# Products of constants on TensorE in a two-layer macaron network: one at the start becomes 76 spread over two stages

## The chip, the cores and the metric

The kernel runs on all eight cores of one Trainium2 chip. Each core takes two of the sixteen sequences and runs the whole network on them; the cores exchange nothing. A run's time is the device time of the slowest core in microseconds. A profile adds, for one execution, a trace of every instruction of every core; the rows below come from core 4, the slowest of that execution.

## The reference

The input is 16 sequences of 256 tokens of width 128. Six residual layers follow, each on layer-normalised rows:

```python
x = x + 0.5 * L0_ffn(layernorm(x))    # 16 experts, 88 wide, top 2 by softmax
x = x + L0_attn(layernorm(x))         # state-space mixer with a causal convolution of 4 taps
x = x + 0.5 * L0_ffn(layernorm(x))
x = x + 0.5 * L1_ffn(layernorm(x))    # 8 experts and a shared one, 256 wide, top 2 by sigmoid
x = x + L1_attn(layernorm(x))         # 16 heads of 8, rotary, ALiBi, causal softmax
x = x + 0.5 * L1_ffn(layernorm(x))
```

The products are kept near float32 by splitting each operand into a high and a low float16 part and adding three products of the parts.

## The kernel before

**Layers, stages, steps.** A core has two sequences, q = 0 and q = 1. A stage is one layer of one sequence. In the expert layers every expert is computed for every token and then weighted by its gate, which is zero for experts that were not chosen. A stage of the first kind (F0) has 6 steps of two tiles of 128 hidden units, one of the second kind (F1) has 9 steps of one expert each. A step g is: the gate product A (`experts_gate`, three passes of two 128x256 products), the up product U (`experts_up`), the activation on ScalarE (L810), products on VectorE (L1090 the activation by the up product; in F0 also L1109 by the spread gates G that TensorE makes, L1405), a high part on ScalarE (L819), a low part on GpSimd (L660), and the down product on TensorE (`experts_down`, L1423).

**The first layer.** The rows of a sequence are loaded, normalised (VectorE statistics L969, ScalarE L787), transposed on TensorE (`rows`, L1330, called T below) and split. The router's logits (L1347) go through VectorE and GpSimd (L1013 to L1069, L650 to L653) to become gates, which TensorE transposes (L1360), ScalarE copies (L801), and TensorE spreads over the experts (L1405). Between the F0 steps TensorE also multiplies the four taps of the convolution into the input projection (L1445).

**The first attention.** The attention of q = 0 overlaps the last F1 steps of the layer before it, that of q = 1 overlaps the second half of q = 0 and the beginning of the last expert layer. For each sequence: projection (L1316, 12 products of 256 columns), rotation on VectorE (L1253 to L1260), spreading of the heads over 32-row groups (L1552 the constant rows, L1558 the two parts), six score tiles "first0" to "first5" (L1533 the mask, L1537 the products) whose maxima VectorE takes (L1270), the maxima transposed (`maxima_transpose`, L1568 to L1573), six score tiles "second0" to "second5", two exponentials each on ScalarE (L898 and L900), their low part on GpSimd (L725) or, for two of six, on VectorE (L1290), and the weighting of the values (`weighted`, L1642, called pv, 24 products of 9 columns). Two PSUM pairs are shared by all of it in turn (`PAIR_ORDER`): a score tile can only be written when the tile two places before it has been read.

**The order of the work.** Each engine's work is written as tracks: generators that give a planned time from the table `AT` and then issue instructions. `interleave` merges the tracks of an engine by planned time, the lower track first among equals. Planned times set only the order in each engine's queue; the waits on semaphores set the times on the chip. So an instruction that is put into TensorE's order stands in front of everything with a later planned time.

**What TensorE does first.** It waits until GpSimd's fills of constants are done (`zeroed`; one of them sets `gT` to zero) and until the identity matrix is loaded. `FILL_START` (1) products of the identity by the raw rows, float32, 256 columns, stand behind the first transposes and write a PSUM half that nothing reads (`idle_bank`).

Of the kernel before, what the change touches and what calls it, by code (L numbers as in the profile page):

```python
# [24 lines left out]
NSEQ = BATCH // CORES  # L25
P = 128
SEQ = 256
TOK = NSEQ * SEQ
NT = TOK // P
ST = SEQ // P  # L30
# [9 lines left out]
EXPERT_TABLE = {kind: 3 * (k + 1) for kind, k in EXPERT_ROW.items()}  # L40

FILL_START = 1

HEADS, HD, STATE, TAPS = 4, 64, 64, 4
# [18 lines left out]
PER_STAGE = {"F0": (TILES["F0"] + 1) // 2, "F1": E1 + 1}  # L65
# [21 lines left out]
def interleave(*tracks):  # L87

    heads = [[at, k] for k, t in enumerate(tracks) if (at := next(t, None)) is not None]  # L90
    while heads:
        heads.sort()
        at, k = heads[0]
        later = next(tracks[k], None)
        if later is None:
            heads.pop(0)
        else:
            assert later >= at, (k, at, later)
            heads[0][0] = later

def build(nc, io):
    ctx = ExitStack()
    with ctx:
# [60 lines left out]
        x, xn = sb("x", [P, NT, P]), sb("xn", [P, NT, P])  # L165
# [4 lines left out]
        ident, identb = sb("ident", [P, P]), sb("identb", [P, P], BF16)  # L170
# [17 lines left out]
        gparts, gT = sb("gparts", [P, NT, P], BF16), sb("gT", [P, TOK], BF16)  # L188
# [32 lines left out]
        maskq, maskk = sb("maskq", [P, 512], BF16), sb("maskk", [P, 512], BF16)  # L221
# [21 lines left out]
        gate_bank, up_bank, down_half, misc_bank = sets[2][:, 0:512], sets[2][:, 512:1024], bO, bT  # L243
        ring, spread_gates = [sets[0][:, 0:512], sets[0][:, 512:1024], sets[1][:, 0:512]], sets[1][:, 512:1024]
        pair = [sets[0], sets[1]]
        start_bank, idle_bank = ring[0], ring[1]
# [242 lines left out]
        DVE_PLO = [q * NU + n for q in range(NSEQ) for n in (2, 5)]  # L489
        DVE_PHI = []  # L490

        BY_TANH = [10, 11, 42, 43, 44, 45, 46]

        def f0_steps(g):
# [35 lines left out]
        def wait_gate_bank(eng, g):  # L530

            if g - 1 in BY_TANH:
                eng.wait_ge(S["e_swish_ready"], BY_TANH.index(g - 1) + 1)
            elif g:
                eng.wait_ge(S["e_act_ready"], g)
# [374 lines left out]
        def _(dve):  # L910
# [163 lines left out]
            def swished():  # L1074
                for g, st in enumerate(STEPS):
                    if g in BY_TANH:
                        yield AT["v"][g]
# [233 lines left out]
        def _(pe):  # L1311
# [5 lines left out]
                return ins  # L1317

            pe.wait_ge(zeroed, FILLS)
            pe.wait_ge(ident_loaded, 16)  # L1320

            def rows():
                for k, (kind, layer, q) in enumerate(BOUNDS):
                    yield AT["T"][k]
                    pe.wait_ge(S["r_xn_ready"], k + 1)
                    misc_wait(pe, ("rows", k), 0)
                    if k == A_ROWS[1]:
                        pe.wait_ge(S["e_h_ready"], 1 + max(g for g, st in enumerate(STEPS) if st.layer == 3))
                    for n, t in enumerate(seq_tiles(q)):
                        ins = nc.tensor.transpose(misc_of(("rows", k))[:, n * P:(n + 1) * P], xn[:, t, :], ident[:, :])  # L1330
                    ins.then_inc(S["r_xnT_ready"], 1)
                    if k == 0:
                        for _ in range(FILL_START):
                            nc.tensor.matmul(idle_bank[:, 0:SEQ], ident[:, :], x[:, 0:ST, :].rearrange("p t d -> p (t d)"), start=True, stop=True)

            def logits():
                for s, (kind, layer, q) in enumerate(STAGES):
                    yield AT["logits"][s]
                    e = {"F0": E0, "F1": E1}[kind]
                    if kind == "F0" or s == 2 * NSEQ:  # L1340
                        pe.wait_ge(router_lo, 1 if kind == "F0" else 2)
                    misc_wait(pe, ("rows", BOUNDS.index(STAGES[s])), 1)
                    misc_wait(pe, ("logits", s), 0)
                    for t in range(ST):
                        tok = slice(q * SEQ + t * P, q * SEQ + (t + 1) * P)
                        for n, (p, r) in enumerate(PASSES):
                            ins = nc.tensor.matmul(misc_of(("logits", s))[:, t * e:(t + 1) * e], xs[p][:, tok], wrs[kind][:, r, :],  # L1347
                                                   start=t == 0 and n == 0, stop=n == 2, skip_group_check=True)
                    ins.then_inc(S["e_logits_ready"], 1)

            def gates_transposed():
                for s, (kind, layer, q) in enumerate(STAGES):
                    if kind == "F0":
                        yield AT["gatesT"][s]
                        if s == 0:
                            pe.wait_ge(router_loaded, ALL_ROUTER)
                        pe.wait_ge(S["e_parts"], s + 1)
                        misc_wait(pe, ("gatesT", s), 0)
                        for n, t in enumerate(seq_tiles(q)):
                            ins = nc.tensor.transpose(bTb[:, n * P:(n + 1) * P], gparts[:, t, :], identb[:, :])  # L1360
                        ins.then_inc(S["e_gatesT_ready"], 1)
# [12 lines left out]
            def experts_gate():  # L1374
                for g, st in enumerate(STEPS):
                    yield AT["A"][g]
                    if st.i == 0:
                        pe.wait_ge(S["r_xhi_ready"], st.bound + 1)
                    if g in (0, 2):
                        pe.wait_ge(w0lo, g + 1)  # L1380
                    if g == F1_FIRST:
                        pe.wait_ge(w1lo, len(LATE))
                    wait_gate_bank(pe, g)
                    expert_in(g, "w1g", gate_bank, "e_a_ready")

            def experts_up():
                for g, st in enumerate(STEPS):
                    yield AT["U"][g]
                    if g in (0, 2):
                        pe.wait_ge(w0lo, g + 2)  # L1390
                    wait_up_bank(pe, g)
                    expert_in(g, "w1u", up_bank, "e_u_ready")

            def gates_spread():
                for g, st in enumerate(STEPS):
                    if st.kind == "F0":
                        yield AT["G"][g]
                        if g == 0:
                            pe.wait_ge(sel_loaded, 16)
                        if st.i == 0:  # L1400
                            misc_wait(pe, ("gatesT", st.stage), 1)
                        if g:
                            pe.wait_ge(S["e_h_ready"], g)
                        for half, t in enumerate(st.tiles):
                            ins = nc.tensor.matmul(spread_gates[:, half * SEQ:(half + 1) * SEQ], sel[:, t * P:(t + 1) * P], gT[:, seq_cols(st.q)],  # L1405
                                                   start=half == 0, stop=True, skip_group_check=True)
                        ins.then_inc(S["e_g_ready"], 1)

            def experts_down():
                for g, st in enumerate(STEPS):  # L1410
                    yield AT["down"][g]
                    if g in (0, 2):
                        pe.wait_ge(w0lo, 5 + g // 2)
                    if st.kind == "F1" or st.i == 0:
                        wait_down_bank(pe, g)
                    opens, closes = (st.i == 0, st.last) if st.kind == "F0" else (True, True)
                    pe.wait_ge(S["e_hhi_ready"], g + 1)
                    for n, (p, r) in enumerate(PASSES):
                        if n == 2:
                            pe.wait_ge(S["e_hlo_ready"], g + 1)  # L1420
                        for half, tile in enumerate(st.tiles):
                            for t in range(ST):
                                ins = nc.tensor.matmul(down_half[:, t * P:(t + 1) * P], ehh[p][:, g % HHDEEP, half * SEQ + t * P:half * SEQ + (t + 1) * P],  # L1423
                                                       W["w2", st.kind][r][:, tile * P:(tile + 1) * P],
                                                       start=opens and n == 0 and half == 0 and t == 0,
                                                       stop=closes and n == 2 and half == len(st.tiles) - 1, skip_group_check=True)
                    ins.then_inc(S["e_down_ready"], 1)
# [199 lines left out]
            def weighted(q):  # L1627
# [24 lines left out]
                for t in range(ST):  # L1652
                    ins = nc.tensor.matmul(misc_bank[:, SEQ + t * P:SEQ + (t + 1) * P], oTa[:, t * P:(t + 1) * P], wo[:, :], start=True, stop=True)
                ins.then_inc(S["ya_ready"], 1)

            both = range(NSEQ)
            interleave(rows(), logits(), gates_transposed(), experts_gate(), experts_up(), gates_spread(), experts_down(), mixer(),
                       *(values(q) for q in both), *(attention(q) for q in both), *(weighted(q) for q in both))

# [92 lines left out]
```

## Time and profile before

| what | value |
|---|---|
| median of 3 runs | 262.22 us (261.6 to 262.62) |
| the profiled execution | 262.05 us |
| its span on core 4, the slowest | 260.0 us |
| spans of the other cores | 257.5 to 259.7 us |
| busy share of TensorE, VectorE, ScalarE, GpSimd | 84%, 69%, 58%, 52% |
| mean granted TensorE clock, every core | 0.940 or 0.941 |

### The profile page before, as it was taken

The page shows a single profiled execution, that of the slowest core. Times are in us where ns is not written, and L with a number is a line of the kernel's source. Part 1 is how long each engine was busy: PE and PEld are TensorE (multiplying, and loading weights), DVE is VectorE, ACT ScalarE, POOL GpSimd, SP SyncE. Part 2 cuts the span into 40 slices and gives each one's busy share as a digit, 9 for nine tenths or more (in the row PEclk, how much of TensorE's full clock was granted, in tenths as well). Part 3 has the DMA queues.
Part 4 walks back from the last instruction along what each step waited for, and adds up shares of the span by engine and source line. Part 5 has one row for each costly group of instructions (what it writes and reads, how often), then busy time and mean ns, then how long its engine had stood idle before and what let it go on. Part 6 is the DMA issues. An engine that isn't in the chain of part 4 may idle for free.

```text
span 260.0 us, 6356 instructions; the slowest of 8 cores (257.5 to 260.0 us)
## 1 busy us (share of the span) xinstructions
PE 217.4 (84%) x2398; PEld 170.9 (66%) x2398; DVE 178.2 (69%) x536; ACT 150.9 (58%) x258; POOL 134.4 (52%) x148
## 2 busy tenths in 40 slices
PE   0082999999769969979999999885976999999993
PEld 0061767797547748749898788553653477888892
DVE  2246795758648786887867867983167768877753
ACT  3164544899956735546575466258802399965460
POOL 3112534699896226537667463326601067975562
PEclk9998599999959999999999999999579599999999
DMA  5996549300000002200000000000000000000000
GB/s 134 292 349 149 160 146 275 127 0 4 1 0 3 0 0 73 92 3 0 4 4 0 3 3 0 3 0 4 0 3 0 3 0 4 3 4 3 20 3 20
DMA packets 7021, 12.27 MB, mean 47 GB/s; under 512 B 2256, under 2 KB 5072, under 8 KB 6480
## 3 DMA queue, kind: packets, MB, share of 16 engines
q1 hardware_dynamic: 6128, 10.48, 12.9%
q10 hardware_dynamic: 864, 1.40, 2.2%
q8 instruction: 19, 0.31, 0.5%
q14 instruction: 10, 0.08, 0.1%
HBM read 11.61 MB, written 0.26 MB: 46 GB/s over the span
## 4 chain that ended last, share of the span: by engine, by line
PE 48%; DVE 23%; ACT 10%; issue 9%; DMA 3%; DVEq 3%; POOL 2%; SPq 1%; ACTq 0%; POOLq 0%
PE set L1370 20%; PE bO L1423 10%; DVE stage_mem L1270 4%; DMA x<-x_dram 3%; DVE work_mem L1090 3%; PE set L1445 3%; DVEq L918 2%; PE set L1316 2%; DVE x L1138 2%; PE set L1558 2%; PE set L1533 2%; PE set L1405 1%; PE set L1537 1%; ACT work_mem L810 1%; DVE work_mem L1109 1%
## 5 line engine op out<-in xcount | busy, mean ns | idle before, releaser
L660 POOL TENSOR_TENSOR work_mem<-work_mem 128x512 f16<-128x512 f32 (+1 forms) x60 | 68.0, 1137 | 51.0 <-ACT work_mem L819 50.5
L819 ACT ACTIVATE work_mem<-work_mem 128x512 f16<-128x512 f32 (+1 forms) x60 | 36.7, 616 | 31.8 <-DVE work_mem L1090 24.5
L810 ACT ACTIVATE work_mem<-set 128x512 f32<-128x512 f32 (+1 forms) x60 | 34.6, 576 | 23.1 <-PE set L1370 17.6
L1090 DVE TENSOR_TENSOR work_mem<-work_mem,set 128x512 f32<-128x512 f32 (+1 forms) x53 | 35.6, 671 | 15.0 <-PE set L1370 7.5
L1423 PE MATMUL bO<-w2F1hi,work_mem 128*128 128x128 f16 x288 | 27.9, 219 | 1.5 <-DVE x L1138 1.4
L725 POOL TENSOR_TENSOR seq_mem<-work_mem,seq_mem 128x1024 f16<-128x1024 f32 x8 | 17.0, 2130 | 19.6 <-ACT seq_mem L900 19.6
L628 POOL TENSOR_TENSOR rstd<-vpe,neghalf 128x2 f32<-128x2 f32 x12 | 8.8, 732 | 27.2 <-DVE vpe L978 27.2
L1423 PEld LDWEIGHTS bO<-w2F1hi,work_mem 128*128 128x128 f16 x288 | 19.9, 98 | 3.2 <-DVE x L1138 2.1
L1138 DVE SCALAR_TENSOR_TENSOR x<-bO,rgate,x 128x128 f32<-128x128 f32 x64 | 19.3, 344 | 2.5 <-PE bO L1423 2.2
L1109 DVE TENSOR_TENSOR work_mem<-work_mem,set 128x512 f32<-128x512 f32 (+1 forms) x24 | 15.3, 639 | 4.1 <-PE set L1405 3.2
L787 ACT ACTIVATE xn<-x,shift,rstd 128x128 f32<-128x128 f32 x24 | 10.5, 484 | 12.6 <-DVE shift L992 12.6
L1330 PE MATMUL bT<-ident,xn 128*128 128x128 f32 x20 | 4.9, 334 | 14.4 <-ACT xn L787 14.3
L1423 PE MATMUL bO<-w2F0hi,work_mem 128*128 128x128 f16 x176 | 16.4, 219 | 0.7 <-POOL work_mem L660 0.6
L1370 PE MATMUL set<-xhi,w1uF1hi 128*128 128x256 f16 x72 | 14.1, 277 | 1.4 <-DVE work_mem L1090 1.1
L1270 DVE TENSOR_REDUCE stage_mem<-set 128x8 f32<-128x1024 f32 x12 | 14.4, 1218 | 0.7 <-PE set L1537 0.5
L898 ACT ACTIVATE work_mem<-set 128x1024 f32<-128x1024 f32 x12 | 12.4, 1030 | 3.9 <-PE set L1537 3.9
L1370 PE MATMUL set<-xhi,w1gF1hi 128*128 128x256 f16 x72 | 14.0, 277 | 0.1
L1370 PE MATMUL set<-xlo,w1gF1hi 128*128 128x256 f16 x72 | 14.0, 277 | 0.0
L1370 PE MATMUL set<-xhi,w1gF1lo 128*128 128x256 f16 x72 | 14.0, 277 | 0.0
L1423 PE MATMUL bO<-w2F1lo,work_mem 128*128 128x128 f16 x144 | 13.9, 219 | 0.0
L1370 PE MATMUL set<-xhi,w1uF1lo 128*128 128x256 f16 x72 | 13.8, 274 | 0.0
L1370 PE MATMUL set<-xlo,w1uF1hi 128*128 128x256 f16 x72 | 13.7, 273 | 0.0
(259 smaller groups left out, 572.2 us busy)
## 6 DMA issues: line engine op xcount, KB each, us to landing
conv_mem<-convw_dram SPq DMA_DIRECT2D x1, 2304.0 KB, 16.0
stage_mem<-w1g_dram SPq DMA_DIRECT2D x1, 1152.0 KB, 7.5
stage_mem<-w1u_dram SPq DMA_DIRECT2D x1, 1152.0 KB, 11.8
stage_mem<-w_dram SPq DMA_DIRECT2D x1, 1152.0 KB, 14.1
conv_mem<-spreadm_dram SPq DMA_DIRECT2D x1, 512.0 KB, 4.2
stage_mem<-w1g_dram SPq DMA_DIRECT2D x1, 448.0 KB, 11.6
stage_mem<-w_dram ACTq DMA_DIRECT2D x1, 448.0 KB, 12.4
stage_mem<-w1u_dram SPq DMA_DIRECT2D x1, 448.0 KB, 12.5
```

Source lines behind the costliest of these rows:

```text
L660: pool.tensor_tensor(ehh[1][:, g % HHDEEP, 0:w], eh[:, g % HDEEP, 0:w], ehh[0][:, g % HHDEEP, 0:w], ALU.subtract)\
L725: pool.tensor_tensor(plo[:, n % PRING, :], pt[:, n % PTRING, :], phi[:, n % PRING, :], ALU.subtract).then_inc(S["plo_pool"], 1)
L787: ins = act.activation(xn[:, t, :], x[:, t, :], ACT.Identity, scale=rstd[:, t:t + 1], bias=shift[:, t:t + 1])
L810: act.activation(eact[:, g % 2, 0:st.width], gate_bank[:, 0:st.width], func, scale=scale).then_inc(S["e_act_ready"], 1)
L819: act.activation(ehh[0][:, g % HHDEEP, 0:w], eh[:, g % HDEEP, 0:w], ACT.Copy).then_inc(S["e_hhi_ready"], 1)
L898: act.activation(pt[:, n % PTRING, :], src, ACT.Exp, scale=AD ** -0.5)
L1090: return dve.tensor_tensor(dst, act_of(g), up, ALU.mult)
L1109: dve.tensor_tensor(dst, act_of(g), spread_gates[:, 0:st.width], ALU.mult).then_inc(S["e_h_ready"], 1)
L1138: ins = dve.scalar_tensor_tensor(row, down_half[:, t * P:(t + 1) * P], rgate[:, st.stage, t, e:e + 1], row, ALU.mult, ALU.add)
L1270: dve.tensor_reduce(dst, pair_of(q, name)[:, :].rearrange("p (h k) -> p h k", k=P), AX, ALU.max, negate=True)\
L1370: ins = nc.tensor.matmul(dst[:, half * SEQ:(half + 1) * SEQ], W[name, st.kind][p][:, t * P:(t + 1) * P], xs[r][:, tok], start=n == 0 and h ...
L1423: ins = nc.tensor.matmul(down_half[:, t * P:(t + 1) * P], ehh[p][:, g % HHDEEP, half * SEQ + t * P:half * SEQ + (t + 1) * P], W["w2", st.k ...
```

## The change

The one float32 product behind the first transposes goes. In its place TensorE gets three sets of products of 512 columns, of matrices that hold constants, whose results nothing reads:

- at the beginning, ahead of the wait for the identity matrix: 16 products of `gT` by itself, which is still zero then, into `idle_bank`
- in the first layer, by a new track `idle_early`: 2 in front of the first transposes (planned time 8.71), 5 in front of the up product of step 1, 12 in front of the gate product of step 2; also `gT` by `gT`
- in the first attention, by a new track `idle_late`: 2, 3, 7, 2, 2, 3, 9, 4, 3, 4 and 2 products of the bfloat16 identity by the mask `maskq`, into the PSUM half of the gate products (`gate_bank`), which is free from the last F1 step of the layer before on; they wait for that step's activation

The eleven places of `idle_late`, in TensorE's order, and the letters used below: a (2) behind the down product of F1 step 39, b (3) behind the transposed maxima of q = 0, first half, c (7) behind the down product of step 41, d (2) behind pv of tile 0, e (2) behind the transposes of the rows of q = 1, f (3) behind "second5" of q = 0, g (9) behind pv of tile 4, h (4) behind the output projection of q = 0, i (3) and j (4) behind the second and third of the "first" tiles of q = 1, k (2) behind the transposes for the last expert layer of q = 0.

```diff
-FILL_START = 1
+FILL_START = 16
...
+        IDLE_EARLY = [(8.708, 2), (12.248, 5), (14.198, 12)]
+        IDLE_LATE = [(151.948, 2), (153.348, 3), (158.883, 7), (163.443, 2), (165.518, 2), (169.563, 3), (173.723, 9), (179.463, 4),
+                     (181.808, 3), (183.558, 4), (185.908, 2)]
...
             pe.wait_ge(zeroed, FILLS)
+
+            def zero_products(n):
+
+                for _ in range(n):
+                    nc.tensor.matmul(idle_bank[:, :], gT[:, 0:P], gT[:, :], start=True, stop=True)
+
+            zero_products(FILL_START)
             pe.wait_ge(ident_loaded, 16)
+
+            def idle_early():
+                for at, n in IDLE_EARLY:
+                    yield at
+                    zero_products(n)
+
+            def idle_late():
+
+                for at, n in IDLE_LATE:
+                    yield at
+                    wait_gate_bank(pe, NSEQ * (PER_STAGE["F0"] * 2 + PER_STAGE["F1"]))
+                    for _ in range(n):
+                        nc.tensor.matmul(gate_bank, identb[:, :], maskq[:, :], start=True, stop=True)
...
-                    if k == 0:
-                        for _ in range(FILL_START):
-                            nc.tensor.matmul(idle_bank[:, 0:SEQ], ident[:, :], x[:, 0:ST, :].rearrange("p t d -> p (t d)"), start=True, stop=True)
...
-            interleave(rows(), logits(), gates_transposed(), experts_gate(), experts_up(), gates_spread(), experts_down(), mixer(),
+            interleave(idle_early(), idle_late(), rows(), logits(), gates_transposed(), experts_gate(), experts_up(), gates_spread(), experts_down(), mixer(),
                        *(values(q) for q in both), *(attention(q) for q in both), *(weighted(q) for q in both))
```

## Rows read from the trace of the kernel before

**Rows 1.** Spans and granted clock of the cores, the slowest one.

```profile
core 4: 260.0 us, clock 0.941
```

**Rows 2.** The page's 40 slices of 6.5 us, the granted clock in tenths.

```profile
PEclk9998599999959999999999999999579599999999
```

**Rows 3.** Busy time by stretch: from:to, its length, PE, PEld, DVE, ACT, POOL, clock, DMA.

```profile
21.20:24.40 3.20, 0.02 (x1) 0.00 (x0) 3.06 (x8) 0.59 (x1) 1.48 (x4) 1.00 0.59 130
24.40:31.30 6.90, 6.16 (x35) 4.20 (x36) 4.09 (x11) 3.04 (x6) 3.03 (x4) 0.51 0.59 163
...
178.00:181.40 3.40, 1.50 (x35) 1.00 (x28) 0.57 (x3) 2.96 (x5) 2.81 (x3) 1.00 0.03 5
181.40:188.30 6.90, 6.90 (x78) 4.34 (x77) 1.59 (x3) 5.88 (x8) 4.21 (x2) 0.51 0.00 0
188.30:191.70 3.40, 1.45 (x44) 1.34 (x42) 3.40 (x7) 0.60 (x1) 0.00 (x0) 0.99 0.02 5
191.70:195.10 3.40, 3.40 (x38) 2.71 (x39) 1.19 (x3) 0.00 (x0) 0.00 (x0) 0.51 0.00 0
198.50:201.90 3.40, 1.93 (x30) 1.14 (x29) 3.12 (x10) 0.47 (x2) 0.71 (x1) 1.00 0.00 0
201.90:208.80 6.90, 6.76 (x47) 3.35 (x45) 4.78 (x6) 2.47 (x6) 0.00 (x0) 0.51 0.01 2
```

**Rows 4.** Timeline of PE at the start: start, length, instruction, idle before it.

```profile
13.69 0.66 PE L1330 MATMUL bT<-ident,xn 128*128 128x128 f32 x2 [13.69 <-ACT xn L787]
...
20.39 0.39 PE L1370 MATMUL set<-xhi,w1gF0hi 128*128 128x256 f16 x2 [0.90 <-DVE w1gF0lo L929]
...
24.59 0.37 PE L1360 MATMUL bT<-identb,gparts 128*128 128x128 bf16 x2 [3.36 <-issue]
```

**Rows 5.** Timeline of POOL at the start, the last fill.

```profile
1.54 0.66 POOL L609 MEMSET va<- 128x32 f16 x4
```

**Rows 6.** Timeline of DVE, the up product of step 1 used.

```profile
22.30 0.68 DVE L1090 TENSOR_TENSOR work_mem<-work_mem,set 128x512 f32<-128x512 f32 x1
```

**Rows 7.** The chain that ended last, early part: start, length, what.

```profile
14.35 0.85 PE set L1334 x2
...
26.10 1.28 PE set L1370 x6
...
32.47 0.66 PE set L1370 x6
...
34.34 1.94 PE set L1445 x6
```

**Rows 8.** Busy time by stretch, three stretches that another engine fills.

```profile
178.40:185.10 6.70, 5.10 (x76) 3.09 (x76) 1.62 (x3) 6.63 (x9) 4.20 (x3) 0.72 0.00 0
...
26.20:34.30 8.10, 8.10 (x70) 6.37 (x69) 6.91 (x19) 3.46 (x6) 4.13 (x4) 0.69 0.43 127
...
46.50:73.20 26.70, 23.21 (x216) 18.23 (x213) 19.48 (x53) 26.51 (x43) 24.00 (x21) 0.98 0.04 16
```

**Rows 9.** Timeline of PE in the first attention, four of its gaps.

```profile
174.21 0.61 PE L1533 MATMUL set<-maskk,identb 128*128 128x512 bf16 x2 [0.27 <-ACT seq_mem L900]
...
191.65 0.79 PE L1642 MATMUL bT<-va,seq_mem 128*128 128x9 f16 x24 [1.95 <-DVE seq_mem L1290]
...
197.55 0.59 PE L1533 MATMUL set<-maskq,identb 128*128 128x512 bf16 x2 [0.92 <-DVE qka L1263]
...
200.08 0.39 PE L1537 MATMUL set<-qka 32*128 32x128 f16 x8 [0.74 <-DVE stage_mem L1270]
```

**Rows 10.** The chain that ended last, in the first attention.

```profile
185.38 2.69 PE set L1316 x12
...
193.30 1.71 PE set L1558 x8
...
195.32 0.89 PE set L1558 x8
```

## The prediction, made blind

> **What bounds the kernel now.** I read the span and clock of the cores first [rows 1], then the page's slices [rows 2], then busy time by stretch [rows 3], the gaps of TensorE and the chain that ended last [rows 4, 7, 9, 10]. The first view shows a mean granted clock of 0.941, the slices show that the missing 6% lies in a few places (the digits 8 and 5, 5, then 5, 7 and 5), and the stretches give the places exactly. Four of them concern this change: 24.4 to 31.3, 181.4 to 188.3, 191.7 to 195.1 and 201.9 to 208.8, each at 0.51 (1.2 GHz) [rows 3]. A fifth, the single 5 of the twelfth slice, is left alone. The reader is to see two things in the same rows. In each low stretch TensorE is busy nearly all the time (6.16 of 6.90, 6.90 of 6.90, 3.40 of 3.40, 6.76 of 6.90), so there it is the bound or close to it. And just ahead of each it had little to do: 0.02 us of 3.20, 1.50 of 3.40, 1.45 of 3.40, 1.93 of 3.40. Outside these places the kernel is bound by turns by TensorE, ScalarE (46.5 to 73.2: 26.51 of 26.70 us [rows 8]) and chains through VectorE.
>
> **What a product costs.** Six products of 256 columns take 1.28 us in the low stretch and 0.66 us right behind it [rows 7], 0.213 and 0.11 each. A product of 512 columns is twice that: 0.43 us at 1.2 GHz, 0.22 us at 2.4 GHz. That is the whole cost of an added product; its result is read by nobody and adds no wait for another engine. What it delays is everything behind it in TensorE's order.
>
> **The beginning.** The 16 products start when the fills end, at 2.20 (1.54 + 0.66) [rows 5], and take 3.5 to 6.9 us, so they end by 9.1 at the latest; the first transposes start at 13.69 and wait for the normalised rows [rows 4], not for TensorE. The 2 products wait for the identity matrix, which those transposes need anyhow. Cost nothing, covered by at least 4 us of idle time. For the same reason I expect no gain: unless the identity matrix lands late, TensorE idles again for 4 us before 13.69, longer than the 3.2 us after which the clock fell at 24.4 [rows 3, 4], so the first products of the layer should run at 1.2 GHz as they do now. If the clock survived, the 3.6 us from 13.69 would shrink by up to half, 1.8.
>
> The product that goes, 0.85 us on the chain [rows 7], stood between the transposes and the first gate product. ScalarE's copy of the transposed rows must come in between anyway, so the gain is between 0 and 0.85; I take the middle, 0.4.
>
> **The first layer.** 5 products delay the up product of step 1 by 1.1 us. It ended before 19.49 (20.39 less the gap of 0.90 [rows 4]), so now at 20.6; VectorE takes it up at 22.30 [rows 6], behind other work. Hidden, with 1.7 to spare. 12 products, 2.6 us, then stand in the two gaps of 0.90 and 3.36 us [rows 4]; together 17 products, 3.7 us, against 4.26 us. The gates' transposes at 24.59 should not be late. If they ran at 1.2 GHz, 17 products would take 7.3 us and the transposes would be 3.0 us late.
>
> With the gap filled the clock should not fall at 24.4. TensorE's 6.16 busy us of the low stretch would be 3.1, so up to 3.1 are to be had. VectorE, through which every step passes twice, is busy 6.91 us of the 8.10 from 26.2 to 34.3 [rows 8], and can itself be moved up by 1.2 only. The taps at 34.34 [rows 7] need nothing from VectorE, so TensorE can take some of the rest. Between 1.2 and 3.1 I take 1.4, near the lower. With the 0.4: **early gain 1.8 us**. It is passed on: ScalarE's full stretch from 46.5 on begins with products that TensorE delivers. Bounds: a gain of 3.9 (0.85 + 3.1) and a loss of 3.0.
>
> **The first attention.** 41 products, 9.0 us at 2.4 GHz. Against the gaps: g, 9 products or 1.98 us, lies in the gap of 1.95 ahead of the last pv; h, 0.88, in the gap of 0.92; i, 0.66, in the gap of 0.74 [rows 9]. b, d, e and k lie in gaps or VectorE waits of the same kind. Two overshoot. j, 0.88, stands in another gap of 0.74 and costs 0.1. c, 1.54 us, stands ahead of "second1", whose gap was 0.27 [rows 9]; that score tile is up to 1.27 late, and behind it wait ScalarE's exponentials and the transposed maxima. ScalarE is idle 0.44 us in 178.0 to 181.4 [rows 3] and earlier too, and takes up most of it; between 0 and 1.27 I take 0.2. f, 0.66 us, stands directly ahead of the projection of q = 1 with no gap today. But the projection writes a PSUM pair that ScalarE's exponentials must free, and ScalarE is busy 6.63 of 6.70 us up to 185.1 [rows 8]; with TensorE at 2.4 GHz "second5" ends earlier and f fits in front of 185.4. Nothing, or 0.66 if not.
>
> The gains, if the clock stays up: the 12 products of the projection, 2.69 us on the chain [rows 10], become 1.32: 1.4. The eight products of the first spread part take 1.71 at 1.2 GHz while the eight of the second part take 0.89 at 2.4 GHz [rows 10]: 0.8, and the four constant rows ahead of them (four of 256 columns) 0.4: together 1.2. In 201.9 to 208.8 TensorE's 6.76 us would be 3.4; VectorE needs 4.78 of the 6.90 [rows 3], so 2.1. Ahead of it, 198.5 to 201.9, VectorE is the bound (3.12 of 3.40) and nothing is to be had. What stands behind then starts that much earlier, as it hangs on this chain. Sum 4.7 less 0.3: **late gain 4.4 us**, between 8.5 (half of 6.90, of 3.40 and of 6.76, were TensorE alone the bound) and a loss that is worked out under the rivals.
>
> **Against a rule.** In this trace four low stretches hold 24 us [rows 3]. The Trainium skill, "TensorE: Matmul & The Clock Gate", section "What's actually happening", says that for modelling, the ramp penalty is under 1% of a typical kernel's span. By that the whole change could be worth at most 2.6 us of 260 (an estimate from that page), and the sum would be 259.4 instead of 255.9. The trace does not agree: a mean clock of 0.941 [rows 1] is further from 1 than that.
>
> **The sum.** 262.05 (the profiled execution, span 260.0) - 1.8 - 4.4 = 255.85. The median of the runs shown is 0.17 above that execution, so I say **256.0**.
>
> **The rivals.** A, the forecast: the clock stays up in all four stretches. For it: the gaps ahead of each fall are nearly filled. Chance 0.52, own range 253.2 to 258.0.
>
> B: one or two of the four stretches stay low, most likely the one from 181.4: to the 1.50 busy us of 178.0 to 181.4 [rows 3] only e and part of d are added, 0.9 us at most, so it keeps more idle time than the others. Price if that one stays: the 1.4 of the projection and f's three products in line at 0.43, 1.3: 258.7. If the last stays: 2.1, or 258.1; both: 260.8. Should the early products, zeros by zeros, not hold the clock, the early 1.4 is lost: 257.4. Chance 0.24.
>
> C: the clock stays up, but the time was set by others. In 178.4 to 185.1 it is ScalarE, in 198.5 to 201.9 VectorE, and the last expert layer might wait for ScalarE's exponentials anyway. Then the last 2.1 and most of the early gain vanish and what is left is the 2.6 of projection and spreads less 0.3: 259.7, and less where queues swallow that too, up to 262.0. The rule of the page above would end here. Against it: the projection and the spreads are on the chain with VectorE idle behind them (1.19 of 3.40 busy [rows 3]). Chance 0.12, half of it within 0.5%.
>
> D, slower: the products don't lift the clock in the first attention, and run at 0.43 in line. Over the gaps then: f 1.29, g 3.87 - 1.95 = 1.92, h 1.72 - 0.92 = 0.80, i 0.55, j 0.98, k 0.86: 6.4 us. With the early gain 262.05 + 6.4 - 1.8 = 266.7; without it 268.5. It decides as soon as more than 1.8 us of these, the nine of g alone, run in line. Against it: TensorE at 1.2 GHz and always busy got its clock back in each stretch after 3.4 or 6.9 us [rows 3]. That the products do nothing to the clock at all but fit the gaps is the mild form, 262 to 263. Chance of D 0.12, a quarter of it the mild form.
>
> **How the numbers follow.** A measurement of this kernel tells 0.5%, 1.3 us, from no change. Faster by more: 0.52 + 0.24 + 0.06 = 0.82. Within: 0.06 + 0.03 = 0.09. Slower: 0.09. For 8 in 10 the range leaves out D, the upper half of C and the lowest edge of A: 253.0 to 260.8.
>
> **What would show it.** In the trace after, the clock should read 1.00 from 20 to 45 us and from 170 on; the six products of a gate step at 26 us should take 0.66 as at 32 us; the projection 1.3 and the first spread part 0.9; the first taps should start near 32.5, "first0" of q = 1 near 193.2. The gates' transposes should not wait for TensorE, and "second1" should be about 1.1 late without the projection being late. The transposes at about 13.7 should still be followed by products at 0.43 per pair. Wrong would be: a low stretch that stays, a VectorE or ScalarE wait that takes the freed time, or gaps that are shorter on other cores, so that products stand in line there.

## The result, and the profile after

The changed kernel takes 258.34 us (median of 4 runs, 257.83 to 258.82) against 262.11 us (261.6 to 262.62) in the same session: a ratio of 0.9856, 95% interval 0.9826 to 0.9886, or 3.8 us less. Forecast were 6.1 less (256.0, range 253.0 to 260.8). The result is near the price that the first case of rival B named, 258.7, and its place is the one named there: the clock fell again in the stretch from 181, on five of the eight cores. That the number comes so close is in part luck, as the section on the prediction shows: the early gain was smaller than forecast and the late terms were larger.

Some executions of any kernel are slowed by a granted clock of 0.81 on some cores for part of the time; the slow ones are left out of the medians, the profile of narrow_late is read on the four cores without it, and on the third chip named below every profile holds some of it, away from the four places.

First the spans and granted clocks of the cores after, which answer to [rows 1].

```profile
core 0: 253.2 us, clock 0.977
core 1: 253.5 us, clock 0.965
core 2: 255.1 us, clock 0.966
core 3: 254.3 us, clock 0.958
core 4: 256.8 us, clock 0.959
core 5: 253.8 us, clock 0.965
core 6: 254.0 us, clock 0.966
core 7: 254.6 us, clock 0.958
```

Before, all eight stood at 0.940 or 0.941. Now they differ by two hundredths; the slowest core gives the run its time, not the mean of them. The page's slices of that core (slices of 6.4 us, granted clock in tenths), against [rows 2]:

```profile
PEclk9959999999958999999999999999589999999999
```

The 8 and 5 of the fourth and fifth slice are gone, and of the late group "5795" a 5 and an 8 are left. The 5 in the third slice is the start of the first layer, which ran at 1.2 GHz before as well, unrecorded (see the end). Busy time by stretch of core 4, columns as in [rows 3]:

```profile
21.20:24.40 3.20, 3.20 (x19) 1.70 (x19) 2.92 (x10) 2.07 (x3) 0.98 (x3) 1.00 0.61 147
24.40:31.30 6.90, 5.87 (x59) 4.41 (x58) 5.15 (x17) 3.31 (x7) 3.34 (x5) 1.00 0.57 161
...
178.00:181.40 3.40, 2.66 (x46) 1.42 (x46) 0.63 (x1) 3.40 (x6) 2.55 (x2) 0.93 0.00 0
181.40:188.30 6.90, 6.68 (x64) 4.12 (x64) 0.98 (x2) 5.49 (x8) 4.20 (x2) 0.54 0.01 2
188.30:191.70 3.40, 3.33 (x62) 2.38 (x60) 3.20 (x6) 0.60 (x1) 0.00 (x0) 1.00 0.00 0
191.70:195.10 3.40, 3.39 (x49) 2.85 (x48) 1.60 (x4) 0.65 (x2) 0.00 (x0) 1.00 0.02 5
...
201.90:208.80 6.90, 6.81 (x77) 3.87 (x78) 6.06 (x10) 4.70 (x8) 1.56 (x1) 1.00 0.01 2
```

Ahead of 24.4 TensorE is now busy 3.20 of 3.20 us, and the stretch behind it has its full clock; so have 191.7 and 201.9. Only 181.4 to 188.3 is still at 1.2 GHz (0.54), on this core. The same two stretches on core 0:

```profile
178.00:181.40 3.40, 2.77 (x65) 1.89 (x64) 1.61 (x2) 3.40 (x6) 1.04 (x3) 1.00 0.00 0
181.40:188.30 6.90, 6.84 (x91) 4.17 (x89) 3.56 (x7) 4.39 (x6) 4.15 (x2) 1.00 0.01 2
```

Almost the same busy time ahead of it, 2.77 against 2.66, and the clock stays up. Core 0 is 1.6 us further in its program at that time; at the same place of the program (176.42 to 179.82 on core 0) the two are equal, 2.65 and 2.66 us of 3.40. The granted clock from 181.4 to 184.7 is 1.00 on cores 0, 2 and 6 and 0.50 to 0.52 on 1, 3, 4, 5 and 7. What that does is seen in the chain that ended last (start, length, what), on core 4:

```profile
24.73 0.66 PE set L1390 x6
...
173.47 1.46 PE set L1343 x6
...
185.04 1.39 PE set L1343 x3
186.43 2.03 PE set L1319 x12
...
190.17 1.89 PE set L1343 x8
...
193.27 0.87 PE set L1578 x8
```

and on core 0:

```profile
182.42 0.75 PE set L1343 x3
183.23 1.47 PE set L1319 x12
...
186.45 1.96 PE set L1343 x9
...
189.51 0.87 PE set L1578 x8
```

L1343 are the added products, L1319 is the projection, L1578 the spreads. On core 0 the projection takes 1.47 (2.69 before [rows 10]) and f's three products end just as "second4"'s second exponential does (182.00 + 1.09). On core 4 f takes 1.39 in line and the projection 2.03, as its last products get the clock back. The first spread part takes 0.87 on both, 1.71 before.

All cores together, the traces give lengths of stages. A is from the first transposes to the first residual sum (VectorE, L1120 after); B from ScalarE's second exponential of "second4" of q = 0 to the first rotation of q = 1; C from there to the copy of its keys (L1266); D from there to the sum of its mixed rows (L1304).

| us | A, median | B | C | D |
|---|---|---|---|---|
| before | 31.8 | 4.1 to 4.3 (core 3: 3.4) | 8.0 to 8.4 (core 3: 6.8) | 33.0 to 33.3 |
| after, cores 0, 2, 6 | 30.8 | 2.7 | 6.8 | 30.8 |
| after, cores 1, 3, 4, 5, 7 | 30.8 | 4.9 to 5.0 | 6.8 | 30.8 |

C and D are equal on all eight cores to 0.1 us, so of these two and B only B divides them: 1.4 gained on three cores, 0.8 lost on five. The three are not ahead by all of that: cores 2 and 6 have a low stretch of 3.4 us at 83 to 84 and take 139.6 to 139.7 us from the first residual sum to the start of B, the five 138.3 to 138.5. Core 4 gains 1.1 by B's start, loses 0.8 in B, gains 1.4 in C and 2.3 in D, 3.9 in all (each rounded); its first transposes came 0.7 later (14.40 for 13.69), with the rows that it loads, and so its span is 3.2 shorter.

### The profile page after: what moved, and what is told of

Read it like the earlier page. It is cut to its first block, busy times and chain, and to the rows that moved or that the text cites. A ratio compares the mean times of both kernels' runs of the same rounds, so it can differ in the third digit from the quotient of the medians.

```text
span 256.8 us, 6492 instructions; the slowest of 8 cores (253.2 to 256.8 us)
## 1 busy us (share of the span) xinstructions
PE 229.1 (89%) x2461; PEld 174.7 (68%) x2472; DVE 178.5 (70%) x536; ACT 150.6 (59%) x258; POOL 134.4 (52%) x148
## 4 chain that ended last, share of the span: by engine, by line
PE 49%; DVE 22%; ACT 9%; issue 7%; DVEq 5%; DMA 4%; POOL 3%; SPq 1%; ACTq 0%; POOLq 0%
PE set L1390 19%; PE bO L1443 10%; DMA x<-x_dram 4%; DVEq L921 3%; DVE work_mem L1093 3%; DVE stage_mem L1273 3%; PE set L1343 2%; PE set L1319 2%; PE bT L1662 2%; DVE work_mem L1112 2%; DVE x L1141 2%; PE set L1465 2%; PE set L1327 2%; PE set L1553 1%; PE set L1578 1%
## 5 line engine op out<-in xcount | busy, mean ns | idle before, releaser
L790 ACT ACTIVATE xn<-x,shift,rstd 128x128 f32<-128x128 f32 x24 | 10.5, 485 | 12.4 <-DVE shift L995 12.4
L972 DVE BATCH_NORM_STATS2 stats<-x 128x6 f32<-128x128 f32 x24 | 5.8, 284 | 10.8 <-DMA x<-x_dram 10.4
```

The lines of the kernel that those rows point to most:

```text
L790: ins = act.activation(xn[:, t, :], x[:, t, :], ACT.Identity, scale=rstd[:, t:t + 1], bias=shift[:, t:t + 1])
```

## The experiments

Kernels before, early_only, late_only, narrow_late and fill_181 shared one chip (before: 262.31 us), no_start, bridge, fill_72 and bridge_72 another (262.7), the last four a third, slower one (265.91). Ratios are to the kernel before on the same chip, with 95% intervals. The number of cores with a low stretch in each of the four places, in the profiled executions:

| kernel | ratio | us | 24 | 181 | 191 | 201 |
|---|---|---|---|---|---|---|
| before | 1 | 262.11 | 8 | 8 | 7 | 8 |
| change | 0.9856 (0.9826 to 0.9886) | 258.34 | 0 | 5 | 0 | 0 |
| early_only | 0.9929 (0.9901 to 0.9956) | 260.52 | 0 | 8 | 5 | 8 |
| late_only | 0.9861 (0.9823 to 0.9899) | 258.64 | 8 | 3 | 0 | 0 |
| narrow_late, 4 cores read | 0.9969 (0.9951 to 0.9988) | 261.59 | 0 | 4 | 3 | 4 |
| fill_181 | 0.9774 (0.9741 to 0.9806) | 256.27 | 0 | 0 | 0 | 0 |
| minus_de | 0.9837 (0.9812 to 0.9863) | 261.14 | 0 | 8 | 0 | 0 |
| drop_only | 0.9984 (0.9961 to 1.0007) | 265.39 | 8 | 8 | 8 | 8 |

**early_only**: the late products out.

```diff
-        IDLE_LATE = [(151.948, 2), ..., (185.908, 2)]
+        IDLE_LATE = []
```

> The 35 products of the beginning and the first layer alone, none in the first attention. If the early gain is 1.4 to 1.6 us, as the start of the first sum (fsum) of core 4 moved from 32.2 to 30.8 us after its first transposes, the time is 260.6 and the three low stretches of the first attention stand as before. Rival: the early products are worth nothing and the whole 3.8 us comes from the attention: 262.1.

Measured: 1.8 us less than before. A is 30.6 (31.8 before): 1.2 of it lies in the first layer, and the 24-stretch is gone on every core. Where the other 0.6 comes from is not shown: C is 6.8 on three cores and 8.2 to 8.4 on five, but those three need 139.5 to 139.6 us from the first residual sum to B, so that they lose there what C gives them. The time is the one forecast (260.6); by the stages the early set is worth 1.2.

**late_only**: the early products out, the float32 product back.

```diff
-FILL_START = 16
+FILL_START = 1
...
-        IDLE_EARLY = [(8.708, 2), (12.248, 5), (14.198, 12)]
+        IDLE_EARLY = []
...
-            zero_products(FILL_START)
...
+                    if k == 0:
+                        for _ in range(FILL_START):
+                            nc.tensor.matmul(idle_bank[:, 0:SEQ], ident[:, :], x[:, 0:ST, :].rearrange("p t d -> p (t d)"), start=True, stop=True)
```

> The 41 products of the first attention alone, the beginning as before (with the float32 product behind the first transposes). If the two parts add up, 262.1 - 3.8 + 1.5 = 259.8, with the stretch from about 181 low on some cores and the two later ones gone on all. Rival: the late part carries all: 258.3.

Measured: 3.7 us less, nearer to the rival (258.3) than to the sum (259.8). A is 31.7, C and D are 6.8 and 30.8 on all cores; B is 2.7 on five cores and 4.9 on three. Which cores keep the 181-stretch is not the place's doing alone: the same eleven insertions leave it on three cores here and on five after. In the times the two sets don't add up (1.8 and 3.7, against 3.8 together). In the traces they nearly do: from its first transposes to its end a core takes on the mean 1.0 us less than before in early_only, 3.7 in late_only and 4.4 in the change, where two more cores keep the stretch, worth another 0.55 of the mean (2 x 2.2 / 8). The slowest core of the change also started its first transposes 2.1 us later than that of late_only (14.40, 12.25). That is one execution of each; whether it holds for the others is not shown.

**narrow_late**: the 41 late products stay in their places, 8 columns wide.

```diff
-                        nc.tensor.matmul(gate_bank, identb[:, :], maskq[:, :], start=True, stop=True)
+                        nc.tensor.matmul(gate_bank[:, 0:8], identb[:, :], maskq[:, 0:8], start=True, stop=True)
```

> As the change, but each of the 41 products has 8 columns instead of 512: same number of instructions at the same places, with almost no busy time. If the clock is what counts, the late gain is lost, all three low stretches of the attention come back on nearly all cores, and the time is that of the early part alone, about 260.6. Rival: the time moved because of where the instructions stand, or because of the removed float32 product: about 258.3.

Measured: the late gain is gone; the kernel is even 1.1 us slower than early_only. The stretches are back, as core 1 shows.

```profile
178.00:181.40 3.40, 3.08 (x62) 1.91 (x61) 1.61 (x2) 3.40 (x6) 0.89 (x3) 0.50 0.00 0
...
188.30:191.70 3.40, 1.78 (x30) 1.50 (x31) 2.86 (x5) 0.60 (x1) 0.00 (x0) 0.75 0.02 5
...
198.50:205.40 6.90, 6.20 (x58) 3.70 (x54) 5.60 (x10) 2.04 (x5) 0.00 (x0) 0.62 0.00 0
```

So the place in the order, the waits and the count of instructions bring nothing by themselves; the same products at 512 columns do. Whether the 1.1 us are 41 instructions or the draw of the stretches is not settled.

**fill_181**: six more products, in d, ahead of e, in e and ahead of f, all around 178 to 181.

```diff
-        ..., (163.443, 2), (165.518, 2), (169.563, 3), ...
+        ..., (163.443, 4), (165.508, 1), (165.518, 3), (168.618, 2), (169.563, 3), ...
```

> As the change, with six more products between 176 and 181 us: 2 more behind pv of tile 0, 1 ahead of the transposes of q = 1, 1 more behind them, 2 ahead of pv of tile 2, in gaps of 0.48, 0.33, 0.18 and 0.41 us. If the low stretch from about 181, which five of eight cores keep, is what holds the time at 258.3, it goes on nearly all cores, every core comes to about 253 to 254 us of span and the time to about 255.5 to 256.5. Rival: these six delay ScalarE's and VectorE's chain and the stretch is set by something else: 258.3 to 259.5.

Measured: 256.27, six more products and some 2 us less than the change. No core has the stretch, and B is 2.7 on all eight. On its slowest core, 2:

```profile
178.00:181.40 3.40, 3.14 (x47) 1.78 (x48) 1.52 (x2) 3.40 (x6) 1.67 (x2) 1.00 0.00 0
181.40:188.30 6.90, 6.62 (x112) 4.65 (x112) 2.96 (x7) 5.03 (x7) 4.22 (x2) 1.00 0.01 2
```

This is the forecast's case A with its condition met, and its time is near the forecast's (256.0). Part of that is luck: two terms miss in opposite directions, as the next section shows.

**minus_de**: the change without d and e, the four products nearest ahead of 181.

```diff
-        ..., (158.883, 7), (163.443, 2), (165.518, 2), (169.563, 3), ...
+        ..., (158.883, 7), (169.563, 3), ...
```

> The change without the two products behind pv of tile 0 and the two behind the transposes of q = 1, so that the gaps between 177 and 181 us are as in the kernel before. If these gaps decide the stretch, all eight cores are low from about 178 to 181 on for 6.9 us or more, the median core comes to 254.8 us of span and the time to 259. Rival: the stretch comes from the phase of each core alone, five of eight as in the change, 258.3.

**fill_181_again** and **after_again**: fill_181 and the change unaltered, beside it on the same chip.

> The change with six more products between 176 and 181 us, beside the change on the same chip: 0.977 of the kernel before, 2.0 us under the change. Rival: the difference came from the chip or the draw: under 0.5 us.

> The change itself once more, beside the next one on the same chip: 0.985 to 0.986 of the kernel before, with the low stretch from about 180 on some of the cores (five of eight in the first trace). Rival: the first runs were a lucky draw of the clock, and it is nearer to 0.98 or 0.99.

Measured: 261.14 without d and e, 260.6 for the change (0.9807, 0.9787 to 0.9827), 259.1 for fill_181 (0.9739, 0.9713 to 0.9764). The change gains 1.9% on this chip, more than the forecast from its first runs (0.985 to 0.986). With no product there eight of eight cores have the stretch (B 5.0 to 5.6), with four of them five of eight (three of the five for 3.4 us only), with ten none (B 2.7 on all). That order is the evidence for rival B. TensorE's busy time in the 3.4 us read above, at the same place of the program, goes with it: 2.0 to 2.5 us on the cores of minus_de, 2.65 on all eight of the change, 3.1 to 3.3 in fill_181. What decides between the cores of the change, which are equal there, stays open. The steps in time are unequal: from eight cores to five nothing that the intervals tell apart (0.9837 and 0.9807, which overlap), from five to none 1.5 us here and 2.1 between the first runs of the two, intervals apart. With a maximum over cores that is to be expected: five low cores cost nearly what eight do.

**drop_only**: only the float32 product goes; nothing is added.

```diff
-        IDLE_EARLY = [(8.708, 2), (12.248, 5), (14.198, 12)]
-        IDLE_LATE = [(151.948, 2), ..., (185.908, 2)]
+        IDLE_EARLY = []
+        IDLE_LATE = []
...
-            zero_products(FILL_START)
```

> The kernel before without the float32 product behind the first transposes and with no product of constants at all. If that product stood 0.4 us in the way, 262.3 - 0.4 = 261.9, with the same four low stretches. Rival: it shortened the low stretch at the start, so the time rises by 0.5 to 1 us; or nothing.

Measured: 0.4 us less, interval 1.0 less to 0.2 more; not told from nothing. All four stretches are there on all cores. What the change gained is not the product that it dropped.

**no_start**: fill_181 without the 16 and the 2 products ahead of the first transposes.

```diff
-        IDLE_EARLY = [(8.708, 2), (12.248, 5), (14.198, 12)]
+        IDLE_EARLY = [(12.248, 5), (14.198, 12)]
...
-            zero_products(FILL_START)
```

> As fill_181 (0.9774 of the kernel before), without the 16 products at the beginning and the 2 ahead of the first transposes; the 5 and the 12 of the first layer stay. If these 18 do nothing, because TensorE idles for 3.3 to 5.8 us behind them and the first layer starts at 1.2 GHz anyway, the time is that of fill_181, 256.2. Rival: they shorten the low stretch at the start, which lasted 3.3 to 6.9 us on different cores: 257 or more.

Measured: 257.5 (0.9809, 0.9763 to 0.9855). The interval overlaps that of fill_181 with them, but the time itself is the rival's. The stages show little: from the first transposes to the gates' transposes it takes 10.8 us, 10.6 in fill_181, 10.9 before, and A is 30.8 against 30.6 (medians of the cores). So the 18 products buy about 0.2 us by the stages; the times don't exclude more.

**bridge**: fill_181 with 16 products in place of 2 directly in front of the first transposes, so that they reach up to them.

```diff
-        IDLE_EARLY = [(8.708, 2), (12.248, 5), (14.198, 12)]
+        IDLE_EARLY = [(8.708, 16), (12.248, 5), (14.198, 12)]
```

> As fill_181, with 16 instead of 2 products ahead of the first transposes, so that TensorE is busy until about 12 us and the first transposes, at 11.5 to 14.4, follow closely. If the clock then holds, the first products of the layer run at 0.22 instead of 0.43 us for two, the stretch of 3.3 to 6.9 us at the start is gone and up to 1.8 us are gained: 254.5 to 255. Rival: VectorE's weights set the pace there and the gain is under 0.5 us; or the products stand in the way on cores whose rows come early: 256.5.

Measured: 254.84 (0.9718, 0.9674 to 0.9763). TensorE's timeline at the start, core 4 (start, length, instruction, idle before it), first of the change and then of bridge:

```profile
2.25 6.32 PE L1327 MATMUL set<-gT 128*128 128x512 bf16 x18 [2.25 <-POOL va L612]
14.40 0.69 PE L1353 MATMUL bT<-ident,xn 128*128 128x128 f32 x2 [5.82 <-ACT xn L790]
15.56 0.61 PE L1390 MATMUL set<-xhi,w1gF0hi 128*128 128x256 f16 x2 [0.48 <-ACT xhi L797]
15.96 0.63 PE L1390 MATMUL set<-xhi,w1gF0lo 128*128 128x256 f16 x2
...
19.96 1.52 PE L1327 MATMUL set<-gT 128*128 128x512 bf16 x4
...
21.98 2.75 PE L1327 MATMUL set<-gT 128*128 128x512 bf16 x12
...
25.25 0.27 PE L1380 MATMUL bT<-identb,gparts 128*128 128x128 bf16 x2
```

```profile
2.25 10.29 PE L1327 MATMUL set<-gT 128*128 128x512 bf16 x32 [2.25 <-POOL va L612]
12.38 0.38 PE L1353 MATMUL bT<-ident,xn 128*128 128x128 f32 x2
13.24 0.39 PE L1390 MATMUL set<-xhi,w1gF0hi 128*128 128x256 f16 x2 [0.48 <-ACT xhi L797]
13.47 0.38 PE L1390 MATMUL set<-xhi,w1gF0lo 128*128 128x256 f16 x2
...
21.82 0.27 PE L1380 MATMUL bT<-identb,gparts 128*128 128x128 bf16 x2 [1.07 <-issue]
```

In the change TensorE idles 5.82 us after its 18 products, and the pairs behind the transposes step by 0.40 to 0.43; with the idle time filled they step by 0.23, and from the transposes to the gates' transposes it takes 9.44 in place of 10.85. The median of A over the cores is 29.5, where fill_181 has 30.6: that is what the clock at the start is worth, 1.1 us.

**fill_72**: fill_181 with 13 products in the state-space mixer, in front of the fifth low stretch (72.2 to 79.0 on core 4 before), which the change leaves alone.

```diff
+            def idle_mixer():
+                yield 64.45
+                wait_gate_bank(pe, NSEQ * PER_STAGE["F0"])
+                for _ in range(13):
+                    nc.tensor.matmul(gate_bank, identb[:, :], sel[:, 0:512], start=True, stop=True)
...
+            interleave(idle_early(), idle_late(), idle_mixer(), rows(), ...
```

> As fill_181, with 13 products of the identity by the selection matrix in the mixer, in the gap of 3.0 us ahead of the transposes of the normalised inner rows of q = 0. The low stretch at about 72 to 79 us should go on all cores. The chain of the kernel before holds 4.6 us of TensorE's work in it (0.69, 1.93 and 1.94 us); at 2.4 GHz 2.3: the time 254. Rival: VectorE and ScalarE set the pace in the mixer and less than 0.5 us is gained: 256.

**bridge_72**: both.

> Both of the last two at once, all low stretches filled. If the gains add, 252 to 253 us, with a granted clock of 0.99 up to the last 5 us. Rival: later stages wait for others (ScalarE's weights from 46 us on, the exponentials) and the sum is smaller, 254 to 255.

Measured: fill_72 254.8 (0.9699, 0.9661 to 0.9736), bridge_72 253.52 (0.9667, 0.9619 to 0.9715). The granted clock by slices, fill_72 and then bridge_72, each on its slowest core:

```profile
PEclk9859999999999999999999999999999999999998
```

```profile
PEclk9999999999998899999999999999999999999999
```

fill_72 has no low stretch at 72 on any core and comes 0.8 us short of its forecast of 254. bridge_72 lies between the sum of the gains (252 to 253) and its rival (254 to 255): 9.2 us less than before, with products of constants and without the float32 product, and the mean clock is 0.991 to 0.999 on its cores. Two of them still have a stretch of 3.4 us at 24, two others one at 80.

## Why the prediction was right or wrong, step by step

**What bounds the kernel: right.** Each low stretch that was filled gave back time, and filling nearly all of them gave 3.3%. The rule weighed in the prediction (the Trainium skill, "TensorE: Matmul & The Clock Gate", section "What's actually happening": for modelling, a ramp penalty under 1% of a typical span) put the change at 259.4 at best, by the prediction's estimate. The measurement decides against it here: 1.4% for the change, 2.3% for fill_181, 3.3% for bridge_72.

**The price of a product: right.** Twelve took 2.59 at 2.4 GHz in the chain of core 4, 0.216 each; f's three at 1.2 GHz 1.39, 0.46 each.

**The beginning: right in cost, and in gain as far as it can be told.** The 18 products end by 8.6 and the transposes wait 5.82 us more for the normalised rows; the pairs behind them still step by 0.40 to 0.43, as was said. By the stages no_start leaves 0.2 us to them, and bridge shows why: the idle time behind them.

**The removed product, 0.4:** drop_only measured 0.4, but its interval holds nothing as well. The traces add what the prediction left out: that product was also work for TensorE at the start. With it the clock came back 2.7 to 5.0 us after the first transposes (before and late_only), without it 3.6 to 6.7 (drop_only, on another chip), and from the first transposes to the gates' transposes drop_only takes 10.8 us, before 10.9. So hardly anything of its 0.85 us in line is gained; that the later clock takes it back is argued, not shown.

**The first layer: the mechanism right, the step "the gates' transposes should not wait for TensorE" wrong on most cores.** The 3.7 us set against gaps of 4.26 took all 17 products at full clock. On five cores the clock stayed low for 6.8 us at the start and came back 5.5 to 6.7 us after the first transposes (2.8 to 4.9 before), so that the 17 products took 4.3 us (1.52 for the five, of which one record is missing, and 2.75), the up and gate products around them ran slowly too, and the gates' transposes stood directly behind TensorE's own work (25.25 on core 4, no wait shown; 0.2 us at most on the others of the five) where core 0 shows 0.93 us of idle time. The time up to them, 10.8 to 11.1 there and 9.9 to 10.6 on the other three, is hardly that much shorter than before (10.5 to 11.0). From there on the gain is as forecast: the first taps 1.8 earlier on core 4, counted from the first transposes (18.7, 20.5 before), the median of the cores 1.3. At the first residual sum 0.9 to 1.2 are left (the change, early_only) of the 1.8 forecast.

**The first attention: the terms right, the condition not met.** On a core with the clock up the terms are, forecast and measured: projection 1.4 and 1.4 (B), spreads 1.2 and 1.3 (C), the last stretch 2.1 and 2.3 (D). "second1" is 1.1 late, as forecast: from the second exponential of "second0" to that of "second1" every core takes 4.03 us, 2.97 before. Up to "second2" ScalarE makes up 0.96 of it (3.06 for 4.02), so c costs 0.1 where 0.2 was set; j's 0.1 is not told apart. f is hidden behind the exponential on core 0. g takes 1.96 us in a gap of 1.95 and costs 0.1 at most. That is 4.9 us (5.0 less c's 0.1) where 4.4 were forecast, 4.7 less 0.3. The miss has the other sign than that of the early gain, and in fill_181, where the clock stays up, the two nearly cancel.

The step that failed is "the clock stays up in all four stretches". It stayed up in three. That d and e might be too little there was rival B (chance 0.24), and it is what happened on five cores; minus_de and fill_181 show it by taking d and e out and by adding six. Its price was named as 2.7 (1.4 of the projection, 1.3 of f); measured is 2.2 (B at 4.9 to 5.0, not 2.7), since the last products of the projection get their clock back. What the prediction did not consider is that the eight cores would not share the outcome. It took a stretch as either gone or there. Three of eight cores have the low stretch in late_only and five in each of the two traces of the change, and in all three traces the slowest core is one that has it; so the chance to weigh was that it is gone on all eight.

**Rivals C and D** are excluded: D would have left products at 0.43 in g, h and i on core 4, where eight take 1.89; C would have left D at 33, and it is 30.8.

## What to carry to other kernels

Look at the granted clock by stretch before counting instructions: idle time ahead of a busy stretch can halve the clock in it, and products of constants that fit the gap give it back at little cost, if they reach right up to the work that follows. Fill each gap until the clock stays up on every core, as the slowest one sets the time, and an insertion that is enough on three of eight leaves the time to the other five. Test it by one that is surely too much: six more products made this kernel faster.

## What the runs showed of the hardware

- The same instructions at the same busy share kept the clock on some cores and lost it on others: 2.65 us of 3.40 on core 0 (1.00 behind it), 2.66 on core 4 (0.54). At the start of the change three cores were low for 3.4 us and five for 6.8. The Trainium skill, "TensorE: Matmul & The Clock Gate", section "What's actually happening", says that the number of slow products at the start differs from one run of a kernel to the next, as the chip's watch doesn't begin with the kernel; that the clock came back between 3.5 and 6.7 us after the first transposes on the eight cores of one execution agrees with it.
- A stretch of 3.4 us at 81 to 85 us comes on some cores and not on others: on core 3 before, on two in late_only, whose program is that of before up to there, on two in the change, on three in bridge, on none in fill_181. So it is not the change that brings it.
- Products of zeros held the clock as those of the identity by the mask did: with the early set the 24-stretch is gone on all cores read, but for 3.4 us of it on two cores each of bridge and bridge_72, whose clock was up at the start.

The trace's granted clock can read full where it isn't. Before, the pairs behind the first transposes step by 0.42 to 0.43 us, as after, but the view there says 1.00, as core 4's first record of the clock is its rise at 17.6:

```profile
13.60:17.40 3.80, 3.71 (x21) 2.70 (x22) 0.97 (x5) 2.02 (x5) 0.00 (x0) 1.00 1.04 374
```

In the change, where the clock had risen once by then, the record says 0.50 in the same place. The step of equal products is the safer reading, and the mean of 0.941 before leaves the start out.
